# A perceiver block: first attention as one program, y scaled in natural layout, and another order in the last heads

**Trace summary.** One profiled execution on the slowest core, in us unless ns is written; L12 is line 12 of the kernel. 1 busy time (PEld: TensorE's weight loads), 2 busy tenths in 40 slices (PEclk: granted clock), 3 DMA queues, 4 the chain that ended last, 5 costly groups with the idle time before them and its releaser, 6 DMA issues.

```text
span 979.7 us, 18928 instructions
## 1 busy us (share of the span) xinstructions
PE 902.2 (92%) x6783; PEld 823.3 (84%) x6783; DVE 734.6 (75%) x1150; ACT 606.1 (62%) x1046; POOL 477.5 (49%) x312
## 2 busy tenths in 40 slices
PE   5999999899997999999999999997489999799996
PEld 4997888778886789999989998875379999699996
DVE  6456667654437458889999998887788888899964
ACT  4414343465524468888888888783567787566662
POOL 0220000234426697676767676661177666266673
PEclk9999999989998999999999999999599999799999
DMA  6566676576662778656565555545033433224221
GB/s 269 225 221 234 247 285 221 230 301 256 258 186 82 208 234 259 207 171 189 164 193 175 185 165 174 191 152 192 13 139 120 172 120 137 86 88 169 90 86 44
DMA packets 80006, 174.79 MB, mean 178 GB/s; under 512 B 7584, under 2 KB 57536, under 8 KB 77376
## 3 DMA queue, kind: packets, MB, share of 16 engines
q1 hardware_dynamic: 79456, 173.82, 51.4%
q10 hardware_dynamic: 480, 0.03, 0.0%
HBM read 161.51 MB, written 11.53 MB: 177 GB/s over the span
## 4 chain that ended last, share of the span: by engine, by line
PE 28%; POOL 13%; issue 12%; DVE 7%; ACT 4%; DMA 2%; SPq 1%; POOLq 0%; DVEq 0%; ACTq 0%
POOL W_all L1941 7%; PE bank L51 6%; PE bank L52 6%; PE bank L53 6%; POOL W_all L1687 4%; PE bank L1179 3%; PE bank L1208 3%; PE bank L1209 2%; PE bank L1224 1%; ACT bank L1339 1%; DVE sx L1036 1%; DMA ring<-in_L_ffn_W_dram 1%; DVE am L1405 1%; DMA ring<-in_L_attn_Wq_rope_dram 1%; POOL wl L849 1%
## 5 line engine op out<-in xcount | busy, mean ns | idle before, releaser
L51 PE MATMUL bank<-act_all,W_all 128*128 128x256 f32 (+1 forms) x512 | 156.4, 305 | 9.0 <-DVE act_all L2070 3.4
L849 POOL TENSOR_TENSOR wl<-ring,wh 128x1024 fp32r<-128x1024 f32 x68 | 161.6, 2397 | 0.0
L51 PE MATMUL bank<-act_all,wh 128*128 128x256 f32 x512 | 145.4, 284 | 3.9 <-POOL wl L849 1.8
L53 PE MATMUL bank<-act_all,W_all 128*128 128x256 f32 (+1 forms) x512 | 145.9, 285 | 0.0
L52 PE MATMUL bank<-act_all,wh 128*128 128x256 f32 x512 | 145.2, 283 | 0.0
L53 PE MATMUL bank<-act_all,wl 128*128 128x256 f32 x512 | 144.5, 282 | 0.0
L458 POOL TENSOR_TENSOR xa_WT_l<-ring,xa_WT_h 128x1024 fp32r<-128x1024 f32 x16 | 41.3, 2603 | 187.1 <-ACT xa_WT_h L453 187.1
L1941 POOL TENSOR_TENSOR W_all<-rnd,W_all 128x512 fp32r<-128x512 f32 x72 | 94.3, 1321 | 63.8 <-ACT W_all L1869 63.7
L846 POOL CAST wh<-ring 128x1024 fp32r<-128x1024 f32 x68 | 68.8, 1041 | 100.7 <-PE bank L53 89.9
L1400 DVE TENSOR_TENSOR pl<-bank,ph 128x512 f16<-128x512 f32 x128 | 87.9, 687 | 32.7 <-ACT ph L1349 29.9
L51 PEld LDWEIGHTS bank<-act_all,W_all 128*128 128x128 f32 x512 | 98.2, 192 | 11.9 <-issue 5.2
(11 more groups left out here) (239 smaller groups left out, 2578.8 us busy)
## 6 DMA issues: line engine op xcount, KB each, us to landing
ring<-in_ctx_dram SPq DMA_DIRECT2D x16, 2048.0 KB, 7.9
ring<-in_L_attn_Wq_rope_dram SPq DMA_DIRECT2D x32, 1024.0 KB, 6.5
ring<-in_L_ffn_W_dram SPq DMA_DIRECT2D x16, 2048.0 KB, 7.6
panel<-in_L_ffn_W_dram SPq DMA_DIRECT2D x48, 512.0 KB, 4.3
w1p<-in_L_ffn_W_dram SPq DMA_DIRECT2D x16, 512.0 KB, 4.2
ring<-in_L_xattn_Wq_dram SPq DMA_DIRECT2D x2, 2048.0 KB, 11.6
ring<-in_L_xattn_Wk_dram SPq DMA_DIRECT2D x2, 2048.0 KB, 8.0
opv<-stage SPq DMA_DIRECT2D x32, 128.0 KB, 1.7
```

The lines of the kernel that those rows point to most:

```text
L51: pe.matmul(out, lh, rh, start=start, stop=False, skip_group_check=True)
L53: return pe.matmul(out, ll, rh, start=False, stop=stop, skip_group_check=True)
L849: pool.tensor_tensor(half_of(l, i), half_of(r, i), f32(half_of(h, i)), ALU.subtract).then_inc(w_lo, 1)
```

**Timings so far.**

| | us |
|---|---|
| median of 3 runs | 982.55 (981.29 to 984.93) |
| the profiled execution's own time | 981.53 |
| its span | 979.7 |
| TensorE busy | 902.2 (92%) |
| VectorE busy | 734.6 (75%) |
| ScalarE busy | 606.1 (62%) |
| GpSimd busy | 477.5 (49%) |
| mean granted TensorE clock | 0.972 |

**Reference program.**

```python
x = x + xattn(layernorm(x), ctx)      # softmax((y Wq' + bq)(ctx Wk' + bk)' / 32) @ ctx
x = x + attn(layernorm(x))            # latent attention, 128 heads of 8 with a rotary part of 64, then Wo
x = x + ffn(layernorm(x))             # linear8bit(linear8bit(y, W1, b1), W2, b2), W1 (4096, 1024)

def _linear8bit(x, W, b):
    col_max = jnp.max(jnp.abs(x), axis=tuple(range(x.ndim - 1)))
    outlier = col_max > 3.0
    x_in, x_out = jnp.where(outlier, 0.0, x), jnp.where(outlier, x, 0.0)
    y = quant_rows(x_in) @ quant_rows(W).T       # scale = absmax of the row / 127
    return y + x_out @ W.T + b
```

**Patch.** It does four things. The two programs of the first attention become one, with the first chunk's exponentials, transposes and splits done per row tile inside the last step of the scores. At the FFN's start the row maxima of y are taken in natural layout (the turned and masked y is turned back), y is scaled there, and turned once more for rounding; GpSimd scales the first two loads of W1, and the sqrt table is loaded ahead. In the last heads VectorE's work comes in another order, and the last tile of outputs is loaded by two queues and combined by GpSimd and VectorE together. The chain of small operations in layer norm is shorter. Cut:

```diff
...
+            link(dve.tensor_scalar(lnv[:, 3, t:t + 1], mv[:, t, 1:2], EPS, -0.5, ALU.add, ALU.mult))
...
-            link(dve.tensor_tensor(rr, r, r, ALU.mult))
-            dve.wait_ge(ln_var, n * QT + t + 1)
-            link(dve.tensor_tensor(w, rr, var, ALU.mult))
-            link(dve.tensor_scalar(v, w, -0.5, 1.5, ALU.mult, ALU.add))
-            link(dve.tensor_tensor(rstd, v, r, ALU.mult))
+            link(dve.scalar_tensor_tensor(out=w, in0=r, scalar=r, in1=half_var, op0=ALU.mult, op1=ALU.mult))
+            link(dve.scalar_tensor_tensor(out=rstd, in0=w, scalar=1.5, in1=r, op0=ALU.add, op1=ALU.mult))
...
+                        for kk in (2 * (k % 4), 2 * (k % 4) + 1):
+                            if first_turn is not None and t == 1 and kk == FIRST_TURN_AT:
+                                first_turn(0)
...
+                act.wait_ge(s_ready, 2 * NCTX)
+                high_rows(act, 0, USE_ATTEND)
+                load_exp(act, qbk[:, 0:1])
+                scores_out(NCTX - 1, 1, 0)
+                first_exps(0)
+                first_turned(0)
+                scores_out(NCTX - 1, 1, 1)
...
+                def shift(t):
+                    dve.wait_ge(s_max, 2 * (NCTX - 1) + t + 1)
+                    link(dve.tensor_reduce(rmax[:, t:t + 1], cmax[:, t, :], axis=AX.X, op=ALU.max, negate=True))
+                    dve.tensor_scalar_mul(nbias[:, t:t + 1], rmax[:, t:t + 1], float(D) ** -0.5).then_inc(nb_ready, 1)
...
+                low_rows(dve, 0, 0, (0, 1), n_dve)
+                panel_maximum(NCTX // 2 - 1, 1, 0)
+                scores_maximum(NCTX - 1, 0)
+                shift(0)
+                panel_maximum(NCTX // 2 - 1, 1, 1)
+                first_low(0)
+                scores_maximum(NCTX - 1, 1)
+                shift(1)
+                panel_maximum(NCTX // 2 - 1, 1, 2)
...
-                        for a in range(4):
-                            pe.matmul(bank[4 + a][:, :], zero[:, 0:P], zero[:, :], start=True, stop=False,
-                                      skip_group_check=True)
+                        def first_turn(q):
+                            pe.wait_ge(p_ready, q + 1)
+                            for t in range(CH):
+                                last = pe.transpose(bank[q][:, t * P:(t + 1) * P], prob[0][:, q, t * P:(t + 1) * P], ident[:, :])
+                            last.then_inc(pt_ready, 1)
...
+                        def first_step():
+                            for q in range(QT):
+                                pe.wait_ge(pt_lo, 2 + q + 1)
+                                if q == 1:
+                                    pe.wait_ge(s_out, SBANKS + 2 * NCTX)
+                                for t in range(CH):
+                                    if q == 0 and t < 2:
+                                        pe.wait_ge(n_dve, t + 1)
+                                    elif q == 0:
+                                        pe.wait_ge(n_pool, t - 1)
+                                    for h in range(2):
+                                        last = values(0, t, q, h, t == 0, False)
+                                        if q == 0 and (t, h) == SECOND_TURN_AT:
+                                            first_turn(1)
+                                    if q == 1 and t == 0:
+                                        turn(1, 1)
+                            last.then_inc(pv_done, 1)
...
+                        scores_scalar(act, first_exps, first_turned)
+                        landed(act, 1, USE_ATTEND)
+                        act.wait_ge(s_ready, 2 + 2 * NCTX)
+                        high_row(1, 0)
+                        first_exps(1)
+                        exp(1, 1, 0)
+                        first_turned(1)
+                        exp(1, 1, 1)
+                        for j in range(1, CH):
+                            high_row(1, j)
+                        turned(1, 1)
...
+                        def first_low(q):
+                            dve.wait_ge(pt_hi, q + 1)
+                            own = slice(q * P, (q + 1) * P)
+                            dve.tensor_tensor(pt_l[0][:, :, own], bank[q][:, :].rearrange("p (t k) -> p t k", t=CH),
+                                              f32(pt_h[0][:, :, own]), ALU.subtract).then_inc(pt_lo, 1)
...
+                        scores_vector(dve, first_low)
+                        low_rows(dve, 1, 1, (0,), n_dve)
+                        first_low(1)
                         maxima(0, 0)
-                        with dve.Fori(0, NCTX // 2 - 1) as i:
+                        low_rows(dve, 1, 1, (1,), n_dve)
+                        low_p(1, 1)
+                        maxima(0, 1)
+                        chunk(1, 0)
...
+                    store_outputs(sp, NG - 2)
+                    load_outputs(sp, NG - 2)
                     store_outputs(sp, NG - 1)
-                    load_outputs(sp, NG - 1)
+                    load_outputs(sp, NG - 1, range(2))
...
+                    ot_high(act, 3)
+                    load_outputs(act, NG - 1, range(2, GROUP))
+                    ot_high(act, 4)
...
+                        if g == NG - 1:
+                            ot_low(dve, 2)
...
-                        if g == NG - 2:
-                            maximum_w1(NF - 1)
+                    for op in range(2):
+                        combine(dve, NG // 4 - 2, op)
                     stage_outputs(dve, NG - 1)
-                    for op in range(4):
+                    for op in (2, 3):
                         combine(dve, NG // 4 - 2, op)
+                    ot_low(dve, 3)
+                    maximum_w1(NF - 1)
                     dve.wait_ge(wo_hi, KT - 4)
                     dve.tensor_tensor(WO_l[KT - 1], wo_raw(KT - 1), f32(WO_h[KT - 1]), ALU.subtract).then_inc(wo_dve, 1)
-                    ot_low(dve, 3)
                     dve.wait_ge(w1_max, NF - LATE)
                     link(dve.tensor_scalar(sw1[:, :], am1[:, :], 1.0 / QMAX, TINY_SCALE, ALU.mult, ALU.max))
                     link(dve.reciprocal(rw1[:, :], sw1[:, :]))
-                    for op in range(4):
-                        combine(dve, NG // 4 - 1, op)
+                    dve.wait_ge(o_loaded[LAST % 2], (LAST // 2 + 1) * 4 * GROUP * 16)
+                    dve.reciprocal(rsum[:, :], part(LAST, 3)).then_inc(o_sum, 1)
+                    dve.wait_ge(o_sum, LAST * 3 + 1)
+                    dve.wait_ge(o_added, 2)
+                    dve.tensor_tensor(oT[:, LAST, :], oT[:, LAST, :], rsum[:, :], ALU.mult).then_inc(o_norm, 1)
                     ot_low(dve, 4)
...
+                    pool.wait_ge(o_loaded[LAST % 2], (LAST // 2 + 1) * 4 * GROUP * 16)
+                    pool.tensor_tensor(oT[:, LAST, :], part(LAST, 0), part(LAST, 1), ALU.add).then_inc(o_added, 1)
+                    pool.wait_ge(o_added, 1)
+                    pool.tensor_tensor(oT[:, LAST, :], oT[:, LAST, :], part(LAST, 2), ALU.add).then_inc(o_added, 1)
...
+                    def y_turned():
+                        pe.wait_ge(o_staged, NG)
+                        for t in range(QT):
+                            for k in range(KT):
+                                if k % 4 == 0 and t == 0:
+                                    pe.wait_ge(y_act, k // 4 + 1)
+                                elif k == 0:
+                                    pe.wait_ge(y_dve, 1)
+                                elif k == 4:
+                                    pe.wait_ge(y_act, 3)
+                                c = (k % 2) * T + t * P
+                                last = pe.transpose(bank[4 + k // 2][:, c:c + P], onat[:, t, k * P:(k + 1) * P], ident[:, :])
+                                if t == QT - 1 and k % 2:
+                                    last.then_inc(y3_ready, 1)
+                            if t == 0:
+                                pe.wait_ge(t_first, CH)
+                                pe.wait_ge(x2_done, 2)
+                                for k in range(EARLY):
+                                    turn(0, 0, k)
+                    def masked_rows():
+                        for h in range(2):
+                            pe.wait_ge(y_masked, 4 + 2 * h)
+                            if h:
+                                pe.wait_ge(y_masked7, 2)
+                            for t in range(QT):
+                                for k in range(4):
+                                    last = pe.transpose(bank[4 + 2 * h + t][:, k * P:(k + 1) * P],
+                                                        ym[:, 4 * h + k, t * P:(t + 1) * P], ident[:, :])
+                                last.then_inc(m_ready, 1)
+                    def y_scaled():
+                        pe.wait_ge(row_factor, 1)
+                        for a in (6, 7):
+                            pe.matmul(bank[a][:, :], zero[:, 0:P], zero[:, :], start=True, stop=False, skip_group_check=True)
+                        for k in range(KT):
```

(196 more changed lines are left out.)

209 lines of the change are left out of this document (166 added, 43 removed).

**After the run.** Run time went down by 1.0%.

| | before | after |
|---|---|---|
| median, us | 983.22 (981.29 to 984.93, 4 runs) | 971.61 (970.49 to 973.34, 4 runs) |
| ratio | | 0.9897, 95% interval 0.9879 to 0.9915 |
| the profiled execution's own time, us | 981.53 | 973.34 |
| its span, us | 979.7 | 971.3 |
| GpSimd busy, us | 477.5 | 505.7 |

The kernel is 10 to 12 us faster (10.1 by the ratio, 11.6 by the medians), and the profiled execution, the slowest of the four, is 8.4 us shorter in its span. GpSimd has 28 us more to do.

What follows compares the result with a forecast made beforehand. The prediction took the kernel as bound by TensorE over most of its span, with the change acting at two hand-overs where TensorE isn't: 982.5 - 6.5 - 10.5 - 0.5 = 965 us, range 958 to 973.

Steps and rivals of the forecast that it cites:

- first hand-over: Between the last scores product and the first values product: TensorE goes from one into the next, 6.5 us off.
- The FFN's start: From layer norm to GpSimd's unbroken stream of W1's splits: y earlier, cheaper row factors, shorter VectorE queue, together 10.5 us off.
- y comes earlier: Layer norm ahead of the FFN: W1's scaling and the table load leave ScalarE's path, last combination shared; some 5 us.
- Row factors of y: At the FFN's start: column maxima, masks, two rounds of transposes and four row maxima replace the old chain, 2 us off.
- the strongest way to the other side: GpSimd's eight W1 scalings cost several times 1.04 us, y's halves and splits queue behind: about 986 us; slower had 0.02.
- second hand-over: From the products with Wo through layer norm into the FFN, where TensorE waits; 10.5 us off in all.
- From the row factors to the steady stream: Early FFN: the spread and four scalings of y leave VectorE's queue, 3 to 4 us off until GpSimd's splits run unbroken.
- shorter layer norm chains: Layer norm's chains of small operations, made shorter by the change: 0.5 us more off.

**Why the prediction had the direction right and the size wrong.**

**The outcome and its main cause.** The prediction was 965 us, 17.5 us less than before, with a range of 958 to 973. The measured 971.61 us lies near the slow end of that range, and the gain is 10 to 12 us (ratio 0.9897, interval 0.9879 to 0.9915). About three quarters of it is the first hand-over. The FFN's start, from which 10.5 us were expected, gave little: everything but the first attention together is worth some 3 us by the times (971.61 us against 974.49 with the first attention alone changed). In the trace the FFN's start became 1.6 us longer (72.71 us against 71.14, from the last tile of head outputs to the steady stream of W1's splits), in the execution with W1's third load cut short 2.1 us shorter (69.03). The main cause is the price of W1's scaling on GpSimd: 2.82 us for 128x1024, where I had reckoned with the 1.04 us of GpSimd's cast of that size. With the same scalings on ScalarE, where one takes about 1.1 us, the kernel took 966.30 us instead of 971.61, and the stretch was 66.06 us. That this is close to the predicted 965 is in part luck, since the other terms were off both ways (see the sum below).

**The first hand-over: right, and larger than said.** The step was that TensorE would go from the last scores product into the first values product, worth 6.5 us. The gap between the two fell from 10.1 to 0.23 us, and with the first attention alone changed the kernel took 974.49 us, 7.5 to 8.3 us less than before.

**y comes earlier: right mechanism, two thirds of the size.** The step was that layer norm no longer waits for ScalarE's scalings and table load, and that the shared combination saves some time, together 5 us. From the last output tile to a complete y it took 13.34 us instead of 15.95, so 2.6 less, and the shared combination just ahead of it took 1.81 us instead of 2.59: 3.4 us in all. What was missed is TensorE's clock. TensorE ran out of work earlier, stood idle for 3.85 us instead of 2.18 before the last 12 products with Wo, and then did them 0.43 us apart instead of 0.23: 5.34 us instead of 3.06. The granted clock from 669.8 to 675.3 us was 0.53, near the lower of its two levels (1.2 and 2.4 GHz); before it was 1.00. The Trainium skill, "TensorE: Matmul & The Clock Gate", Part 1, puts it as "the default state is throttled, and activity releases the throttle"; these rows agree. With W1 scaled on ScalarE and 16 matmuls of zeros in that gap, the products were 0.23 us apart and y was complete 1.25 us sooner after the last tile; the time fell from 966.30 to 964.99 us, which is within the uncertainty.

**Row factors of y: here the step failed.** The step was that column maxima, masks, two rounds of transposes and four row maxima cost 2 us less than the old chain, with GpSimd's scalings put at nothing, as if hidden beside them. The order itself was sized well: with the scalings on ScalarE it took 8.16 us from a complete y to its row factors instead of the old 9.88. But in the changed kernel it took 14.36 us, in two ways. TensorE turns W1 between the two row tiles of y, and stood until 683.35 us for the fourth scaling, so that the first column maximum started 3.9 us after y was complete instead of 0.6 (with the scalings on ScalarE). And the four comparisons of the column maxima (two numbers in each of 128 partitions) took 0.72 to 1.11 us instead of 0.17 while GpSimd scaled the second load. At 1.04 us each, an estimate, all eight scalings would have ended by 680.3 us, ahead of the complete y at 681.84, and neither would have arisen. With only the second load's scalings on ScalarE the comparisons took 0.17 again and the wait stayed: 10.76 us, and 967.64 us in all. By the traces that is about half of what both loads gave back (3.1 of 6.6 us), by the median times three quarters (4.0 of 5.3), so how the loss splits between the two ways isn't settled. It also varies: in another execution of the same code, with only the third load of W1 cut short, the comparisons took 0.88, 0.17, 0.31 and 0.61 us and the row factors 11.57 us.

The Trainium skill, "SBUF — State Buffer", section "Who interferes with whom", says that VectorE's copies, casts and scalar operations can need the port pair that it shares with GpSimd, whichever comes second waiting for the whole instruction of the other, and that its reductions never do. The trace agrees in kind: the comparisons are operations that grew, while three of the four column maxima beside them kept 0.68 to 0.69 us (the one that shows 1.03 ended together with the slowed comparison ahead of it). Not every small operation grew: twelve of layer norm on one number per partition, from 675.3 to 680.6 us, kept 0.14 to 0.22 us beside the same scalings. And the wait wasn't for the whole instruction: the first comparison, from 686.51 to 687.23 us, began and ended inside one scaling, from 686.10 to 688.92. How long such a wait lasts is left open here.

The prediction had named this as the strongest way to the other side, as scalings at several times the cast's price with y's halves queued behind them, at 986 us, with 0.02 for a slower kernel. The mechanism happened at 2.7 times the price, though nothing queued behind the scalings: they ended at 694.6 us, ahead of the row factors at 696.2. It ate most of the second hand-over's gain, and the first one kept the kernel faster. A price taken from another operation of the same size was the weakest point of the sum, and it should have widened the range on its slow side.

**From the row factors to the steady stream: the gain wasn't there.** The step was that four scalings of y leave VectorE's queue, and that this brings 3 to 4 us. VectorE was busy for 35.7 us of that stretch instead of 39.6, but the stretch took 45.01 us instead of 45.31, and 44.5 to 45.3 us in every kernel tried. So VectorE's work alone doesn't set it. Of the 38.9 us from the first FFN product on TensorE is busy for 35.6 (before 35.1 of 40.0): more turns of W1 fall into that time (90 matmuls against 76), and the first product comes 6.1 us after the row factors instead of 5.3, with y scaled and turned once more. The third load of W1 was a suspect; cut to 32 KB, it shortened the stretch by 0.47 us only. ScalarE there waits 2.3 us for the spread row factors before it scales the third load, and TensorE 2.2 us for that scaling. That moving the spread would help wasn't tried; what else holds the stretch stays open.

**Sum.** From the expected 17.5 us, the trace takes away 6.5 at the row factors (4.5 more instead of 2 less), 3.2 behind them, 1.6 ahead of them and the 0.5 of the shorter layer norm chains, which the 3.4 us above hold already. It gives back 2.8 at the end of the heads, where the last outputs were ready 9.3 us earlier instead of the 6.5 of the first hand-over. That leaves 8.5 us, and the span is 8.4 us shorter. How long the heads take differs between executions: in two kernels that are the same up to there, the last head output was copied out at 657.67 and at 660.27 us. That is as large as the terms here, so single spans were compared by stretches, and the stretches scatter too. So these terms are those of one pair of executions, and the times of the kernels decide the main cause.

**What to carry to other kernels.**

Price an operation that moves to GpSimd from a row of that very operation, or give it a wide range: a scaling took 2.7 times a cast of the same size. Work that "runs beside" a critical chain on GpSimd isn't beside it if the chain's engine waits for its first results, or if VectorE's small scalar operations on the chain grow meanwhile, as they did here. When an engine gets ahead and then idles, look for what it does just after the wait: 12 products at about half the clock took 2.3 us longer here.

**What the runs showed of the hardware.**

- A GpSimd multiplication by a number per partition, f32, 128x1024, took 2.82 us, more than its subtraction of two such tensors in the splitting of the heads' weights (2.39 us, mean of 68); 128x512 took 1.55 us.
- A VectorE comparison of 128x2 took 0.17 us alone and 0.17 to 1.11 us beside GpSimd's scalings; a VectorE scaling of 128x512 from SBUF took 0.54 us alone and 0.54 to 1.34 us beside them.
- TensorE's 12 products with Wo ran at a granted clock of 1.00 after a wait of 2.18 us (before the change), and at 0.53 after waits of 3.85 us (after it) and 4.55 us (with the scalings on ScalarE), over the 5.3 us that they took.
